# 24 matmuls ahead of the first routed rows of a mixture-of-experts kernel

## The chip, the core and the metric

The kernel runs on one core of one Trainium2 chip. Its time is the device time of one execution, in microseconds (us). The core has five engines that run their own instruction streams and meet only through semaphores: TensorE (PE; its weight loads are listed apart as PEld), VectorE (DVE), ScalarE (ACT), GpSimd (POOL) and SyncE (SP). An engine's sequencer, which reads the stream, loads registers and issues instructions, has rows of its own (PEldq is TensorE's).

## What is computed

The reference has two parts. The first is a cross-attention-like layer on 4 batches of 512 tokens: queries and keys of a context, their similarities, the sigmoid of the largest 30% of each row, made symmetric, mixed with the layer norm of the input and added to it. The second is a mixture of 8 experts on the layer norm of that result, with the 2048 tokens as rows:

```
probs = softmax(x @ router_w.T); top_w, top_i = top_k(probs, 2); top_w /= sum(top_w)
expert_ffn(x) = bitlinear(up * square(relu(gate)), down_w)      # gate, up = bitlinear(x, gate_w), bitlinear(x, up_w)
out = sum over the experts e of combine[:, e] * expert_ffn_e(x)
```

A bitlinear rounds the weights to -1, 0 and 1 with one scale for a matrix, and the activations to 8 bits with one scale for a row, and multiplies. H is 512 and the inner width 1024.

## The kernel before, in words

The kernel computes the experts only for the tokens that chose them. After the attention part and the router it sorts the 4096 pairs of token and expert by expert into slots; 128 slots are a tile, and there are 39 tiles (TILES), each of a single expert. Tables say which expert a tile has (tab_i), in which of four places in SBUF its weights lie, and which tokens its rows are (tile_tokens).

What sets the order of work is written out by hand: each engine has one function whose instructions run in program order, and a wait on a semaphore holds up all that is behind it on that engine.

Around the change the order is this. VectorE makes one-hot matrices of the slots (place_hot, token_hot, L1202 to L1211) and signals s_hot. It then makes the tables (L1214 to L1227) and signals s_tables (L1228). TensorE in the meantime multiplies the one-hots (L606), which gives the tokens of every tile; VectorE turns this into tile_tokens (L1233 to L1236) and signals s_tokens. POOL then issues the gathers (L467), indirect DMAs that bring 128 token rows each from DRAM: four at once, and each later one when TensorE and VectorE have read the rows of four tiles before.

TensorE waits for s_tables (L614). The call that ends in L666 (its rows have the line L664) then loads 18 words (PAIRS) into registers of TensorE's sequencer, one for each pair of tiles from the third on, and asserts the bounds of each. Then come rows_T(0), rows_T(1), gate_up(0), rows_T(2), gate_up(1), act_T(0) and the loop over the pairs.

- rows_T(i) (L619): waits for the gather of tile i and for ScalarE's copy of the tile before, and transposes the rows into bank 4 with 4 small matmuls (L623).
- gate_up(i) (L628): waits for the expert's weights and for the copy of tile i's transposed rows; two halves of 8 matmuls each, 128x128 by 128x512 in bf16 (L639), into banks 0 to 3.
- act_T(i) (L645, L649) transposes the quantised activations, and down(i) (L653, L659) multiplies them, 8 matmuls into bank 6 or 7.

ScalarE works in this order: copy_xT(0) and copy_xT(1) (L842), squares(0), copy_xT(2), sign, squares(1), copy_T(0), sign, sign, and then tile by tile copy_xT, squares, copy_T and scale_y. squares(i) reads each half of gate_up (L818, L822). A sign (L811) finishes one of the last three weight matrices. VectorE multiplies the squares with the other product (L1265) and quantises (L1272 to L1282). POOL adds the scaled rows of a tile to the output by an indirect DMA (L475), each after the one before has landed. SyncE loads the experts' rounded weights (L387, L396).

bank[7] is also read by weight_scale, for the last time in L1192; bank[6] is first written in this phase by down(0).

Of the kernel before, what the change touches and what calls it, by code (L numbers as in the profile page):

```python
# [53 lines left out]
def build(nc, x, ctxT, wqT, wkT, gamma, routerT, gateT, upT, downT, out):  # L54
# [25 lines left out]
    STAGES = 3  # L80
    ROWS_AHEAD = 4
    EXPERTS_IN = 4
    ARENA = 13392
    SIM_SCALE = 1.0 / (float((D // 4) ** 0.5) * 4)

# [9 lines left out]
    with ctx:  # L95
        def sb(name, shape, dt=F32):
            return ctx.enter_context(nc.sbuf_tensor(name, shape, dt))

        def sem(name):
            return ctx.enter_context(nc.semaphore(name))  # L100

        bank = [ctx.enter_context(nc.psum_tensor(f"bank{i}", [P, 512], F32)) for i in range(8)]


        arena_w = sb("arena_w", [P, EXPERTS_IN * MATS * WLEN], BF16)
        w_out = [sb(f"w_out{s}", [P, WLEN], I16) for s in range(STAGES)]
        w_junk = sb("w_junk", [P, WLEN], I8)
        arena = sb("arena", [P, ARENA], F32)
        ident_f = sb("ident_f", [P, P])
        ident_b = sb("ident_b", [P, P], BF16)  # L110
        tri_b = sb("tri_b", [P, P], BF16)
        ones_b = sb("ones_b", [P, P], BF16)
# [53 lines left out]
        hm = sb("hm", [P, 4, RT])  # L166
        stage_at = (EXPERTS_IN * MATS - 2 * STAGES) * WLEN
        stage = [arena_w[:, stage_at + 2 * s * WLEN:stage_at + 2 * (s + 1) * WLEN].bitcast(F32) for s in range(STAGES)]
# [5 lines left out]
        def carve(n):  # L174
            o = used[0]
            used[0] += n
            assert used[0] <= ARENA, used[0]
            return arena[:, o:o + n]
# [56 lines left out]
        place_hot = carve(PAIRED * P // 2).bitcast(BF16).rearrange("p (n q) -> p n q", n=PAIRED)  # L235
# [48 lines left out]
        s_clipped = [sem(f"weights_clipped{s}") for s in range(STAGES)]  # L284
        s_kept = [sem(f"rounded_weights_kept{s}") for s in range(STAGES)]
        s_zeroed = sem("spare_rows_zeroed")
        s_tables = sem("tile_tables")
        s_gate_up_in = sem("experts_gate_up_expanded")
        s_down_in = sem("experts_down_expanded")
# [48 lines left out]
        SLOT_A, EXPERT_A, EXPERT_B, SLOT_B = 1, 4, 32, 256  # L338
        assert E == 8 and EXPERTS_IN == 4


        @block.sync
        def _(sp):
# [32 lines left out]
            def kept(k):  # L376
                s, turn = place_of(k)
                sp.wait_ge(s_kept[s], 16 * turn + 16)

            def gate_up_in(e):  # L380
                if e:
                    sp.wait_ge(s_gate_up_in, 32 * e)
                for m in range(2):
                    k = e * MATS + m
                    kept(k)
                    o = ((e % EXPERTS_IN) * MATS + m) * WLEN
                    sp.dma_start(slot_w[:, o:o + WLEN], w_dram[k, :, :]).then_inc(s_gate_up_in, 16)  # L387

            def down_in(e):
# [4 lines left out]
                for half in range(2):  # L394
                    o = ((e % EXPERTS_IN) * MATS + 2) * WLEN + half * WLEN // 2
                    sp.dma_start(slot_w[:, o:o + WLEN // 2],  # L396
# [6 lines left out]
            for s in range(STAGES):  # L403
                sp.wait_ge(s_w8[s], LAST_TURN[s])
            for e in range(2, EXPERTS_IN):
                gate_up_in(e)
# [86 lines left out]
        def _(pe):  # L493
# [13 lines left out]
            with pe.Fori(0, B // 2) as b2:  # L507
# [5 lines left out]
                for u in range(2):  # L513
                    b = 2 * b2 + u
                    pe.wait_ge(s_qk_copied, 2 * b + 2)
                    for t in range(RT):
                        pe.wait_ge(s_sim_copied, RT * b + t + 1)
                        nc.tensor.matmul(bank[4 + t % 2][:, :], q_sb[u][:, t * P:(t + 1) * P], k_sb[u],
                                         start=True, stop=True).then_inc(s_sim, 1)
# [59 lines left out]
            for b in range(B):  # L579
                transposes(b, 0)  # L580
                for t in range(RT):
# [3 lines left out]
                    if t:  # L585
# [6 lines left out]
                             start=True, stop=False)  # L592
            for s in range(1, TT):
                nc.tensor.matmul(rank_bank[:, s * E:rows], ones_b[:, :],
                                 m_b[:, 0:TT - s, :].rearrange("p t e -> p (t e)"),
                                 start=False, stop=(s == TT - 1))
            for t in range(TT):
                last = nc.tensor.matmul(rank_bank[:, rows:rows + E], ones_b[:, :], m_b[:, t, :],
                                        start=(t == 0), stop=(t == TT - 1))
# [5 lines left out]
            for n in range(PAIRED):  # L605
                last = nc.tensor.matmul(bank[2][:, 0:2 * TILES], place_hot[:, n, :],  # L606
                                        token_hot[:, n, :, :].rearrange("p w i -> p (w i)"),
                                        start=(n == 0), stop=(n == PAIRED - 1))
# [10 lines left out]
            def rows_T(i):  # L619
                pe.wait_ge(s_xr_in[i % ROWS_AHEAD], 16 * (i // ROWS_AHEAD) + 16)  # L620
                pe.wait_ge(s_xt_copied, i)
                for k in range(KH):
                    last = nc.tensor.transpose(xT_bank[:, k * P:(k + 1) * P],  # L623
                                               xr[i % ROWS_AHEAD][:, k * P:(k + 1) * P],
                                               ident_b[:, :])
                last.then_inc(s_xt, 1)
# [26 lines left out]
            def down(i, par, e, unit=1):  # L653
# [10 lines left out]
            words = nc.values_load_multi_w_load_instructions(  # L664
                pair_words[0:1, 0, 0:PAIRS], engines=[mybir.EngineType.PE], min_val=0,
                max_val=EXPERTS_IN * SLOT_B - 1, bass_reorder=False)[1]  # L666
            rows_T(0)
            rows_T(1)
            gate_up(0, 0, expert(0))
# [681 lines left out]
```

## Time and profile before

| | us |
|---|---|
| median of 3 runs | 583.4 |
| lowest, highest run | 579.86, 586.77 |
| the profiled execution: time | 579.64 |
| its span (first to last instruction) | 577.9 |
| PE busy | 358.3 (62%) |
| DVE busy | 447.4 (77%) |
| ACT busy | 376.9 (65%) |
| POOL busy | 135.9 (24%) |

The page cuts the span into 40 slices of 14.4 us. A digit is the busy share of a slice in tenths, and PEclk is the clock that TensorE was granted, in tenths of full speed: 5 is 1.2 GHz and 9 or more is 2.4 GHz.

```profile
PE   5910000000367467388512769999999999999971
PEclk9965555555587787779755799999999999999997
```

The attention part reaches to slice 16, normalising, sorting and the tables to slice 22, and the experts' tiles take the rest. Start times are in us from the span's start. In a row of the order of time, what stands in brackets is how long the engine was idle ahead of it, and what ended that.

### The profile page before, as it was taken

How to read it: one execution, taken by the hardware profiler on the slowest of the kernel's cores; microseconds unless marked ns; L12 is line 12 of the kernel's file. 1: busy time of each engine (PE TensorE's matmuls, PEld its weight loads, DVE VectorE, ACT ScalarE, POOL GpSimd, SP SyncE). 2: the span in 40 equal slices, each digit the busy share in tenths (PEclk: the TensorE clock that was granted, in tenths of full speed). 3: DMA queues.
4: the chain of work that ended last, by engine and by line, in shares of the span. 5: the costliest groups of instructions: out<-in, count | busy, mean ns of one | idle time of the engine just before them, and what ended most of it. 6: DMA issues, size and time to landing. Idle time of an engine off the chain costs nothing. (4 is left out here: it accounts for less than half of the span.)

```text
span 577.9 us, 8338 instructions
## 1 busy us (share of the span) xinstructions
PE 358.3 (62%) x1956; PEld 194.4 (34%) x1982; DVE 447.4 (77%) x1110; ACT 376.9 (65%) x444; POOL 135.9 (24%) x126
## 2 busy tenths in 40 slices
PE   5910000000367467388512769999999999999971
PEld 2300000000144244256311325555554455555530
DVE  1899998989778879756785458888888888888860
ACT  3656557754456956755792697777777777778750
POOL 3000110100011011000023124444445454454322
PEclk9965555555587787779755799999999999999997
DMA  6956999997468978995047648567677544544342
GB/s 194 407 235 238 388 429 414 407 425 314 145 211 327 383 279 336 381 397 231 1 149 262 262 198 218 140 201 152 192 183 210 99 71 77 83 60 80 37 54 38
DMA packets 25141, 128.70 MB, mean 223 GB/s; under 512 B 3152, under 2 KB 3408, under 8 KB 16912
## 3 DMA queue, kind: packets, MB, share of 16 engines
q1 hardware_dynamic: 11328, 80.89, 36.3%
q0 software_dynamic: 11664, 43.14, 28.7%
q10 hardware_dynamic: 2112, 4.19, 2.0%
q8 instruction: 20, 0.33, 0.2%
q14 instruction: 17, 0.14, 0.1%
HBM read 86.10 MB, written 42.12 MB: 222 GB/s over the span
## 5 line engine op out<-in xcount | busy, mean ns | idle before, releaser
L639 PE MATMUL bank<-arena_w,arena 128*128 x610 | 142.9, 384 | 4.9 <-DVE arena L1265 2.9
L703 ACT ACTIVATE w_junk<-arena_w 128x4096 int8<-128x4096 f32 x24 | 86.7, 3613 | 57.3 <-DMA arena_w<-downT_in 23.5
L475 POOL DMA_INDIRECT out<-arena,tile_tokens x39 | 68.8, 1764 | 116.3 <-DMA out<-arena,tile_tokens 91.4
L639 PEld LDWEIGHTS bank<-arena_w,arena 128*128 128x128 bf16 x624 | 60.3, 99 | 71.3 <-issue 9.0
L1265 DVE TENSOR_TENSOR arena<-bank,arena 128x512 f32<-128x512 f32 x78 | 53.6, 687 | 37.0 <-ACT arena L822 36.9
L451 POOL DMA_DIRECT2D rounded_weights<-w_out x24 | 19.1, 796 | 246.9 <-DVE w_out L948 233.5
L818 ACT ACTIVATE arena<-bank 128x512 f32<-128x512 f32 x78 | 46.6, 598 | 41.3 <-PE bank L639 41.3
L659 PE MATMUL bank<-arena_w,arena 128*128 x300 | 71.2, 379 | 1.3 <-issue 0.7
L503 PE MATMUL bank<-abs_part,ones_f 128*128 (+1 forms) x48 | 11.6, 311 | 89.6 <-ACT w_junk L703 73.0
L999 DVE TENSOR_SCALAR_CACHE_REDUCE arena<-arena_w,now 128x512 f32<-128x512 f32 x80 | 54.6, 740 | 0.2
L822 ACT ACTIVATE arena<-arena 128x512 f32<-128x512 f32 x78 | 49.2, 631 | 2.5
L1272 DVE TENSOR_REDUCE arena<-arena 128x1 f32<-128x1024 f32 x39 | 47.6, 1220 | 4.0
L711 ACT ACTIVATE w_out<-arena_w,wscale 128x4096 int16<-128x4096 f32 x12 | 44.2, 3700 | 9.6 <-DVE wscale L933 6.8
L467 POOL DMA_INDIRECT arena<-token_rows,tile_tokens x39 | 40.7, 1043 | 37.9 <-DVEq L1237 16.1
L537 PE MATMUL bank<-arena 128*128 (+1 forms) x32 | 24.6, 940 | 34.3 <-DVEq L1077 34.3
L503 PEld LDWEIGHTS bank<-abs_part,ones_f 128*128 128x128 f32 x48 | 10.8, 272 | 93.8 <-issue 90.3
L828 ACT COPY arena<-bank 128x1024 bf16<-128x1024 bf16 x39 | 38.8, 995 | 3.3 <-PE bank L649 3.3
L659 PEld LDWEIGHTS bank<-arena_w,arena 128*128 128x128 bf16 x312 | 29.1, 98 | 28.8 <-issue 1.8
L836 ACT ACTIVATE arena<-bank,arena 128x512 f32<-128x512 f32 x39 | 26.9, 689 | 16.3 <-DMA out<-arena,tile_tokens 11.7
L941 DVE TENSOR_SCALAR w_out<-arena_w,wscale 128x4096 int16<-128x4096 f32 x12 | 28.2, 2351 | 3.7 <-DMA rounded_weights<-w_out 3.3
L1276 DVE TENSOR_SCALAR arena<-arena 128x1024 f32<-128x1024 f32 x39 | 29.8, 764 | 1.4
L842 ACT COPY arena<-bank 128x512 bf16<-128x512 bf16 x39 | 22.5, 577 | 11.0 <-PE bank L623 11.0
(208 smaller groups left out, 590.1 us busy)
## 6 DMA issues: line engine op xcount, KB each, us to landing
rounded_weights<-w_out POOLq DMA_DIRECT2D x24, 1024.0 KB, 10.8
arena_w<-gateT_in SPq DMA_DIRECT2D x8, 2048.0 KB, 9.2
arena_w<-upT_in SPq DMA_DIRECT2D x8, 2048.0 KB, 11.0
arena_w<-downT_in SPq DMA_DIRECT2D x8, 2048.0 KB, 11.6
arena_w<-rounded_weights SPq DMA_DIRECT2D x16, 1024.0 KB, 8.3
arena_w<-rounded_weights SPq DMA_DIRECT2D x16, 512.0 KB, 7.2
arena<-x_in SPq DMA_DIRECT2D x4, 1024.0 KB, 8.1
out<-arena ACTq DMA_DIRECT2D x4, 1024.0 KB, 8.7
```

Source lines behind the costliest of these rows:

```text
L467: pool.indirect_dma_start(xr_f[i % ROWS_AHEAD], None, rows_dram[:, :], bass.IndirectOffsetOnAxis(ap=tile_tokens[:, i:i + 1], axis=0)).then ...
L475: pool.indirect_dma_start(sums[:, :], bass.IndirectOffsetOnAxis(ap=tile_tokens[:, i:i + 1], axis=0), y_sb[i % 2], None, compute_op=ALU.add ...
L639: last = nc.tensor.matmul(bank[2 * hf + m][:, :], xT[par][:, k, :], slot_w[:, bass.ds(at + (m * WLEN + k * I + hf * 512), 512)], start=(k ...
L659: last = nc.tensor.matmul(bank[6 + par][:, :], aT[par][:, k, :], slot_w[:, bass.ds(at + (2 * WLEN + k * H), H)], start=(k == 0), stop=(k = ...
L703: nc.scalar.activation(into, stage[s], ACT.Abs, accum_out=abs_part[:, bass.ds(k, 1)]).then_inc(s_abs, 1)
L711: nc.scalar.activation(w_out[s][:, :], stage[s], ACT.Copy, scale=wscale[:, bass.ds(k, 1)]).then_inc(s_w8[s], 1)
L818: nc.scalar.activation(relu_sb[hf], bank[2 * hf][:, :], ACT.Relu).then_inc(s_act_order, 1)
L822: nc.scalar.activation(sq_sb[hf], relu_sb[hf], ACT.Square).then_inc(s_sq, 1)
L828: nc.scalar.copy(aT[par].rearrange("p k n -> p (k n)"), bank[5][:, :].bitcast(BF16)).then_inc(s_at_copied, 1)
L999: chain.note(V.tensor_scalar(junk[i % RT], sim[:, i, :], now[:, 0, i:i + 1], None, ALU.is_gt, ALU.add, accum_out=now[:, 1, i:i + 1]))
L1265: V.tensor_tensor(act_sb[:, hf * 512:(hf + 1) * 512], bank[2 * hf + 1][:, :], sq_sb[hf], ALU.mult).then_inc(s_act, 1)
L1272: chain(V.tensor_reduce(top, act_sb, AX.X, ALU.max, apply_absolute_value=True))
```

## The change

A constant WARM = 24 and a semaphore s_warm, for which nobody waits, are added. On TensorE, between the register loads and rows_T(0), 24 matmuls of 128x128 (ones_b) by 128x512 (the first four columns of place_hot) in bf16 are written alternately to banks 6 and 7, each as a complete sum of its own. Nobody reads the results.

```
+    WARM = 24
...
+        s_warm = sem("warming_matmuls")
...
             words = nc.values_load_multi_w_load_instructions(
                 pair_words[0:1, 0, 0:PAIRS], engines=[mybir.EngineType.PE], min_val=0,
                 max_val=EXPERTS_IN * SLOT_B - 1, bass_reorder=False)[1]
+            for n in range(WARM):
+                nc.tensor.matmul(bank[6 + n % 2][:, :], ones_b[:, :], place_hot[:, 0:4, :].rearrange("p n q -> p (n q)"),
+                                 start=True, stop=True).then_inc(s_warm, 1)
             rows_T(0)
             rows_T(1)
             gate_up(0, 0, expert(0))
```

## Rows read from the trace of the kernel before

**Rows 1.** Stretches, TensorE: us from:to, length, busy (count), clock, DMA share, GB/s.
```profile
307.00:315.00 8.00, 0.00 (x0) 0.50 0.91 331
...
318.60:323.60 5.00, 4.95 (x12) 0.50 1.01 413
323.60:325.00 1.40, 1.40 (x10) 0.95 1.03 413
```

**Rows 2.** Line L664: count, duration ns min/median/max, first and last start.
```profile
L664 PEldq FUSED_REGOPS  x18: 146/146/165, 309.3 to 314.3; - x18
L664 PEldq SEQ_ASSERT  x18: 18/18/28, 309.5 to 314.5; - x18
L664 PEldq TENSOR_LOAD <-pair_words x1: 1812/1812/1812, 307.4 to 307.4; - x1
```

**Rows 3.** Order of time, 308 to 325 us: start, length, engine, line.
```profile
308.61 1.03 POOL L467 DMA_INDIRECT arena<-token_rows,tile_tokens  x1 [16.14 <-DVEq L1237]
...
315.11 0.61 PE L623 MATMUL bank<-ident_b,arena 128*128 128x128 bf16 x4 [8.38 <-DMA arena<-token_rows,tile_tokens]
...
315.75 0.59 ACT L842 COPY arena<-bank 128x512 bf16<-128x512 bf16 x1 [9.55 <-PE bank L623]
316.26 0.95 POOL L467 DMA_INDIRECT arena<-token_rows,tile_tokens  x1 [2.69 <-PE bank L623]
...
317.17 0.61 PE L623 MATMUL bank<-ident_b,arena 128*128 128x128 bf16 x4 [1.46 <-DMA arena<-token_rows,tile_tokens]
...
318.65 5.93 PE L639 MATMUL bank<-arena_w,arena 128*128 x15 [0.87 <-ACT arena L842]
...
321.88 0.60 ACT L818 ACTIVATE arena<-bank 128x512 f32<-128x512 f32 x1 [3.48 <-PE bank L639]
...
324.62 0.60 ACT L818 ACTIVATE arena<-bank 128x512 f32<-128x512 f32 x1 [1.47 <-PE bank L639]
```

**Rows 4.** Line L617, the expert's number for one tile: the sequencer's rows.
```profile
L617 PEldq TENSOR_LOAD <-tab_i x6: 302/321/497, 317.2 to 562.3; - x6
```

**Rows 5.** Order of time: two weight loads of gate_up(0) that follow each other.
```profile
319.51 0.15 PEld L639 LDWEIGHTS bank<-arena_w,arena 128*128 128x128 bf16 x1 [0.28 <-issue]
...
319.93 0.15 PEld L639 LDWEIGHTS bank<-arena_w,arena 128*128 128x128 bf16 x1 [0.28 <-issue]
```

**Rows 6.** The chain that ended last, in order of time: gate_up in the loop.
```profile
349.85 3.45 PE bank L639 x16
```

**Rows 7.** Order of time, TensorE: the rows in which two busy stretches began.
```profile
220.48 5.81 PE L537 MATMUL bank<-arena 128*128 x8 [8.20 <-DVEq L1077]
...
245.99 1.88 PE L570 MATMUL bank<-arena,router_sb 128*8 128x128 f32 x8 [3.44 <-ACT arena L783]
```

**Rows 8.** Stretches, TensorE: columns as in Rows 1, where the clock changed or held.
```profile
224.00:225.00 1.00, 1.00 (x3) 0.62 1.14 469
...
252.00:253.00 1.00, 1.00 (x10) 0.96 0.96 399
...
281.00:282.00 1.00, 0.72 (x5) 1.00 0.00 0
282.00:283.00 1.00, 0.00 (x0) 0.90 0.00 0
...
340.00:342.00 2.00, 0.38 (x4) 1.00 0.53 217
```

**Rows 9.** Order of time, ScalarE to the loop, and a gate_up at full clock.
```profile
326.25 3.62 ACT L811 ACTIVATE w_out<-w_out 128x4096 bf16<-128x4096 int16 x1
...
339.99 0.57 ACT L842 COPY arena<-bank 128x512 bf16<-128x512 bf16 x1
...
342.79 3.62 PE L639 MATMUL bank<-arena_w,arena 128*128 x16 [1.70 <-DVE arena L1265]
...
346.45 0.60 ACT L818 ACTIVATE arena<-bank 128x512 f32<-128x512 f32 x1 [0.45 <-PE bank L639]
```

**Rows 10.** Stretch of the loop over the tiles, TensorE, columns as in Rows 1.
```profile
345.00:557.00 212.00, 208.25 (x1255) 1.00 0.57 125
```

More of the change, by code:

```diff
@@ L82, in build @@
     EXPERTS_IN = 4
+    WARM = 24
     ARENA = 13392
@@ L286, in build @@
         s_zeroed = sem("spare_rows_zeroed")
+        s_warm = sem("warming_matmuls")
         s_tables = sem("tile_tables")
@@ L666, in _ @@
                 max_val=EXPERTS_IN * SLOT_B - 1, bass_reorder=False)[1]
+            for n in range(WARM):
+                nc.tensor.matmul(bank[6 + n % 2][:, :], ones_b[:, :], place_hot[:, 0:4, :].rearrange("p n q -> p (n q)"),
+                                 start=True, stop=True).then_inc(s_warm, 1)
             rows_T(0)
```

## The prediction

> **What bounds the kernel now.** I read the slices of the page first. TensorE's granted clock stands at 5 tenths in slices 21 and 22 (289 to 318 us, the end of the routing) and at 9 (full) from slice 24 to the end of the expert loop. A look at the stretches round the change [rows 1] says the same: from 307 to 315 us TensorE computes nothing at clock 0.50; from 318.6 to 323.6 it is busy without a break, twelve matmuls in 5 us, still at 0.50; only then does the clock rise (0.95 over the next 1.4 us, so it rose near 323.7). The two levels are 1.2 and 2.4 GHz, so the first product of the first tile is run for the most part at half speed. That is what the change is aimed at.
>
> The second view is that of the line just ahead of the new matmuls, L664, which loads 18 words into registers for the loop [rows 2]. It decides the case. TensorE's compute side is idle there, but its sequencer is not: one load of 1.81 us begins at 307.4, and 18 pairs of register operation and assertion follow, the last assertion at 314.5. The wait from 307.4 to 315.1 that looks free in the first view is 7.1 us of sequencer work and some 0.6 us of true waiting.
>
> The third view is the order of time round the first tiles [rows 3]. The first gather is issued at 308.61, and rows_T(0) runs at 315.11, when its rows have landed; ScalarE copies the result 0.64 us after that start; rows_T(1) runs at 317.17, gate_up(0) at 318.65, and ScalarE reads its first half at 321.88 and its second at 324.62. From there ScalarE is busy without a gap up to the copy at 339.99 (copy of tile 2, three sign passes, squares of tile 1) [rows 9], which frees the loop. Then TensorE takes over: from 345 to 557 it is busy 208.25 of 212 us [rows 10]. So whatever moves ScalarE's read at 324.62 moves the end of the kernel one for one, by these two groups.
>
> **The change part by part.** Removed: nothing. Moved: nothing. Added: 24 pairs of weight load and matmul, 128x128 by 128x512 in bf16, and one semaphore that nobody waits for. They read ones_b and the first four columns of place_hot, both complete since the one-hots' signal, and write banks 6 and 7, whose last reader (the weight scales) is ahead of the tables: no wait is added. They stand in program order behind the register work and ahead of rows_T(0).
>
> Start: the last assertion is at 314.5 and the sequencer has nothing left but to issue them, so 314.6. Ends of the range for this term: not before 314.5, and not after 315.1, where rows_T(0) is already seen.
>
> Price of one: the nearest rows are gate_up's own matmuls of the same shape. At the low clock their weight loads follow each other at 319.51 and 319.93, 0.427 us apart [rows 5]; at the full clock 16 take 3.45 us, 0.216 each [rows 6]. How long the low clock lasts into a busy stretch: 5.1 us in rows 1 (318.65 to 323.74); 4.3 us in a stretch that began at 220.48, where the clock averages 0.62 from 224 to 225 and so rose at 224.76; 6.1 us in one that began at 245.99 and rose at 252.08, with lighter matmuls [rows 7, 8]. I take 5.1, as that one has the same matmuls: 12 at 0.427 = 5.1 us, 12 at 0.216 = 2.6 us, together 7.7 us. With 4.3 it is 10 and 14, 7.3 us; with 6.1 it is 14.3 and 9.7, 8.2 us. Bounds from both sides: all 24 at the full clock 5.2 us (excluded, the clock is at 0.50 when they start), all at the low one 10.25 us.
>
> What follows: the fillers end at 314.6 + 7.7 = 322.3 in place of an idle engine at 315.1. rows_T(0) stands behind them and starts at 322.3, 7.2 us late; its rows landed long before. rows_T(1) needs the copy of tile 0: 0.4 us of transposes, 0.6 us of copy and the hand-overs, 1.1 us (in the trace of before it waited longer, for its own gather, and that wait is now gone: the gather has landed). So rows_T(1) at 323.4. From rows_T(1) to gate_up(0)'s first matmul it is 1.48 us (317.17 to 318.65), which is sequencer work again, a load of 0.32 us and the register operations behind it [rows 4], so no clock changes it: 324.9. Then the gain that was meant: gate_up(0) to ScalarE's second read took 5.97 us (318.65 to 324.62); a gate_up at the full clock takes 3.66 (342.79 to 346.45) [rows 9]. So the second read is at 324.9 + 3.66 = 328.5 instead of 324.62.
>
> **Sum:** +7.2 (fillers, against rows_T(0)) - 1.0 (the wait for the second gather that is swallowed: 2.06 us from rows_T(0) to rows_T(1) become 1.1) - 2.3 (gate_up(0) at the full clock) = **+3.9 us**; with the other two rise times +3.5 and +4.4. The rest is priced at nothing, each for a reason: gathers 4 and 5 on POOL wait for rows_T(0) and rows_T(1) and are issued later (gather 4 goes out at 316.26 today) [rows 3], yet tile 4's rows are read only after the copy at 339.99, now 343.9, so over 15 us are left where the first gather took 6.5 from its issue (308.61) to its use (315.11). SP's expert loads wait for nothing of this stretch. VectorE's first product hangs on ScalarE's squares, as before. ScalarE's passes from 325 to 340 all stand behind its second read, so none of them covers the delay. Nothing later has slack to swallow it either: TensorE idles only 3.75 us in the 212 after.
>
> The profiled execution has a span of 577.9 us and a time of 579.64; +3.9 makes 583.5. Its time is 3.8 below the median of the three runs (583.4), which reach from 579.86 to 586.77. Laid on that median the forecast is **587.3 us**, 0.7% more. About 1%, 5.8 us, is what a measurement of this kernel can tell from no change.
>
> **The rivals.**
> *A. The forecast:* as above, +3.5 to +4.4. Chance 0.67.
>
> *B. It works as meant, on the faster side.* The fillers would run from 307.4, end at 315.1 (7.7 us later), and gate_up(0) would start at 318.65 at the full clock, second read at 322.3: -2.3 us, 577.3 against the profile and 581.1 against the median. For it speaks the idle compute side in rows 1. Against it rows 2: the program order puts the register work first and it ends at 314.5. It decides only if the fillers start before some 308. Chance 0.04. Even then it is under 1%.
>
> *C. The clock falls again before gate_up(0), the slower side.* Between the last filler and gate_up(0) are 2.6 us with eight small transposes and nothing else. If the clock is back at 0.50 at 324.9, gate_up(0) takes its 5.97 us as today, and the transposes cost 0.2 more: second read at 322.3 + 1.3 + 1.48 + 5.97 = 331.05, +6.4 us, 589.8 on the median. It decides if the clock falls before some 325. For it: near 282 the clock fell (0.90 from 282 to 283) within 1.2 us of TensorE's last work, after a stretch of transposes and very small matmuls [rows 8]. Against it: from 340 to 342 TensorE was busy for 0.38 us only, with transposes alone, and stayed at 1.00; here dense 512-column matmuls stand right ahead of the gap, as there. Chance 0.14.
> The Trainium skill, "TensorE: Matmul & The Clock Gate", Part 4, says that the full clock doesn't engage for transposes, since they don't count as busy in the same way; by that rule the transposes in the gap hold nothing, which speaks for C and its +6.4, and the row from 340 to 342 shows that a short gap filled with them can still pass without a fall.
>
> *D. The clock doesn't rise during the fillers at all:* 10.25 us, rows_T(0) at 324.85, second read at 333.6, +9.0 us, 592.4. Against it: all three rises came within 6.1 us. Chance 0.04.
>
> *E. The delay is swallowed further on,* or the fillers never hold rows_T(0) up: within a microsecond of now, 583.4. It needs a wait behind 325 that is not of TensorE's or ScalarE's making; the rows leave 3.75 us in all. Chance 0.06. Some 0.05 is left for what I don't see.
>
> **How the numbers follow.** The time is A's, 587.3. A by itself, with the scatter of a median over runs that differ by 7 us, reaches from 584.5 to 590. Taking in C (589.8) and leaving out D above and most of B and E below, the range is **583.8 to 590.5**. Faster by over 1% needs more than twice B's gain: 0.02. Slower by over 1%, beyond 589.2: C, D and a little of A by scatter, 0.20. Within 1%: 0.78.
>
> **What would show it.** Right: in the changed kernel the first filler starts near 314.6, right behind the last assertion, and not near 307.4; the 24 take 7.3 to 8.2 us, about half of them 0.427 us apart and the rest 0.216; rows_T(0) has no wait for its gather any more; gate_up(0) starts near 324.9 at clock 1.00; ScalarE's second read is near 328.5 and the copy of tile 3's rows near 343.9 instead of 339.99; from there each row stands as before, 3.9 us later. Wrong: fillers that start near 307.4 (B), a clock at 0.50 when gate_up(0) starts (C) or a filler stretch of over 9 us (D). If the copy at 339.99 is late by 3.9 and the end is not, the step that failed is the last one, that nothing behind it has slack.

## The result: 0.5% slower, and the profile after

| | before | changed |
|---|---|---|
| median of 17 runs each, us | 583.68 | 586.50 |
| lowest, highest | 579.86, 586.77 | 584.63, 591.68 |
| ratio, 95% interval | | 1.005, 1.0028 to 1.0073 |
| the traced execution: span, us | 577.9 | 583.8 |

The change costs 2.8 us by the medians. The forecast was 3.9 us, 587.3.

The page of the changed kernel: span, TensorE's busy tenths and its clock in 40 slices.

```profile
span 583.8 us, 8385 instructions
...
PE   5910000000449449288414689999999999999971
...
PEclk9965555555687687589756989999999999999996
```

The line of the register work in the changed kernel (count, duration ns min/median/max, first and last start), the answer to [rows 2]:

```profile
L666 PEldq SEQ_ASSERT  x18: 18/18/32, 309.4 to 314.4; - x18
L666 PEldq TENSOR_LOAD <-pair_words x1: 1791/1791/1791, 307.4 to 307.4; - x1
```

The order of time in the changed kernel, the answer to [rows 3]: L670 are the fillers, L625 rows_T, L641 gate_up, L823 ScalarE's reads of its halves, L469 a gather.

```profile
314.49 0.13 PEld L670 LDWEIGHTS bank<-arena,ones_b 128*128 128x128 bf16 x2 [7.99 <-issue]
314.90 6.49 PE L670 MATMUL bank<-arena,ones_b 128*128 128x512 bf16 x23 [8.21 <-issue]
...
321.23 0.38 PE L625 MATMUL bank<-ident_b,arena 128*128 128x128 bf16 x4
...
321.88 0.95 POOL L469 DMA_INDIRECT arena<-token_rows,tile_tokens  x1 [8.35 <-PE bank L625]
...
322.38 0.38 PE L625 MATMUL bank<-ident_b,arena 128*128 128x128 bf16 x4 [0.77 <-ACT arena L847]
...
323.48 3.62 PE L641 MATMUL bank<-arena_w,arena 128*128 x16 [0.72 <-DMA arena_w<-rounded_weights]
325.42 0.60 ACT L823 ACTIVATE arena<-bank 128x512 f32<-128x512 f32 x1 [2.03 <-PE bank L641]
...
327.14 0.60 ACT L823 ACTIVATE arena<-bank 128x512 f32<-128x512 f32 x1 [0.47 <-PE bank L641]
...
342.51 0.57 ACT L847 COPY arena<-bank 128x512 bf16<-128x512 bf16 x1
```

TensorE in stretches of the changed kernel, columns as in [rows 1]:

```profile
314.90:317.60 2.70, 2.70 (x7) 0.50 0.98 360
317.60:321.20 3.60, 3.60 (x18) 0.99 1.02 423
321.20:323.40 2.20, 0.80 (x9) 1.00 1.00 408
323.40:327.10 3.70, 3.62 (x19) 1.00 0.67 270
```

Read together: the first filler comes right behind the last assertion (314.4), as it must by program order, so the idle time ahead of it stays ("issue": the profile shows nobody it waited for; the sequencer was at L666). A trace can lack a matmul's row, and here the first filler's is missing: 24 weight loads are there, from 314.49 on, and 23 matmuls, from 314.90. Counted from the first weight load the fillers take 6.7 us, to 321.2, where rows_T(0) stood at 315.11 before.

The same is true of [rows 3]: gate_up(0) has 16 matmuls, its row there has 15, and its weight loads begin 0.40 us ahead of the row. In the second trace of before, where all 16 are seen, the first matmul stands at its first weight load (319.36). First the first trace, then the second:

```profile
318.25 0.23 PEld L639 LDWEIGHTS bank<-arena_w,arena 128*128 128x128 bf16 x2 [0.73 <-issue]
```

```profile
319.36 0.23 PEld L639 LDWEIGHTS bank<-arena_w,arena 128*128 128x128 bf16 x2 [0.82 <-issue]
319.37 5.61 PE L639 MATMUL bank<-arena_w,arena 128*128 x16 [0.56 <-DMA arena_w<-rounded_weights]
```

So gate_up(0) began at 318.25 in the first trace of before, 1.08 us behind rows_T(1), and took 6.37 us to ScalarE's second read, not 5.97. In the changed kernel it runs at the full clock and takes 3.66. Balance at the second read: 327.14 against 324.62, 2.5 us late. The copy at 342.51 (339.99 before) is late by the same 2.5.

The two spans differ by 5.9 us, though, more than 2.5. What lies between showed only with further traces.

### The profile page after: what moved, and what is told of

Its sections match the earlier page's. It is cut to its first block and busy times, and to the rows that moved or that the text cites. A ratio compares the mean times of both kernels' runs of the same rounds, so it can differ in the third digit from the quotient of the medians.

```text
span 583.8 us, 8385 instructions
## 1 busy us (share of the span) xinstructions
PE 366.3 (63%) x1979; PEld 197.6 (34%) x2006; DVE 447.8 (77%) x1110; ACT 376.7 (65%) x444; POOL 134.3 (23%) x126
## 5 line engine op out<-in xcount | busy, mean ns | idle before, releaser
L641 PE MATMUL bank<-arena_w,arena 128*128 x611 | 143.4, 385 | 6.0 <-DVE arena L1270 3.7
L477 POOL DMA_INDIRECT out<-arena,tile_tokens x39 | 67.2, 1723 | 121.2 <-DMA out<-arena,tile_tokens 84.6
L641 PEld LDWEIGHTS bank<-arena_w,arena 128*128 128x128 bf16 x624 | 60.5, 99 | 72.9 <-issue 10.6
L823 ACT ACTIVATE arena<-bank 128x512 f32<-128x512 f32 x78 | 46.6, 597 | 39.9 <-PE bank L641 39.8
L469 POOL DMA_INDIRECT arena<-token_rows,tile_tokens x39 | 40.7, 1043 | 41.5 <-DVEq L1242 16.1
L505 PEld LDWEIGHTS bank<-abs_part,ones_f 128*128 128x128 f32 x48 | 10.8, 272 | 94.0 <-issue 90.5
## 6 DMA issues: line engine op xcount, KB each, us to landing
rounded_weights<-w_out POOLq DMA_DIRECT2D x24, 1024.0 KB, 10.6
```

The lines of the kernel that those rows point to most:

```text
L469: pool.indirect_dma_start(xr_f[i % ROWS_AHEAD], None, rows_dram[:, :], bass.IndirectOffsetOnAxis(ap=tile_tokens[:, i:i + 1], axis=0)).then ...
L477: pool.indirect_dma_start(sums[:, :], bass.IndirectOffsetOnAxis(ap=tile_tokens[:, i:i + 1], axis=0), y_sb[i % 2], None, compute_op=ALU.add ...
L641: last = nc.tensor.matmul(bank[2 * hf + m][:, :], xT[par][:, k, :], slot_w[:, bass.ds(at + (m * WLEN + k * I + hf * 512), 512)], start=(k ...
L823: nc.scalar.activation(relu_sb[hf], bank[2 * hf][:, :], ACT.Relu).then_inc(s_act_order, 1)
```

## The experiments

Theory T: the fillers stand behind the register work, push rows_T(0) to their own end, win back some 2 us at gate_up(0), and the rest of the kernel passes the balance on one for one; all else that differs between two traces is scatter. Rivals: R1, the fillers also bring on what comes later (spells of half clock, slower adds). R2, the warming gives nothing at gate_up(0). R3, part of a delay is swallowed. R4, it is the fillers and not their place that cost. R5, the register work is on the path before.

All positions in this table are counted from the start of the one-hots' matmuls (304.46 in the first trace of before), since the routing ends up to 4 us apart from trace to trace. "To tile 4" is from the second read to ScalarE's copy of tile 4, "to the end" from there to the end of the span. A ratio is to the runs of before on the same chip.

| kernel | rows_T(0) | second read | to tile 4 | to the end | ratio (95%) |
|---|---|---|---|---|---|
| before, three traces | 10.6, 11.2, 10.7 | 20.2, 20.9, 20.8 | 19.6 each | 233.7, 236.3, 236.6 | |
| changed, three traces | 16.8, 18.1, 18.2 | 22.7, 24.1, 24.2 | 19.6 each | 237.1, 240.5, 238.6 | 1.005; 1.007 (1.0033 to 1.0107) |
| 12 fillers | 15.1 | 21.2 | 19.6 | 236.9 | |
| 48 fillers | 23.3 | 29.3 | 19.6 | 242.0 | 1.0191 (1.0107 to 1.0276) |
| a wait, no fillers | 16.5 | 24.5 | 19.6 | 237.9 | 1.0063 (1.0019 to 1.0107) |
| fillers ahead of the loads | 12.7 | 20.9 | 19.6 | 239.8 | 1.0049 (1.0012 to 1.0086) |
| loads in three parts | 10.3 | 20.1 | 19.8 | 239.6 | 1.0056 (1.0020 to 1.0091) |
| the same, 28 + 4 fillers | 11.2 | 17.3 | 19.7 | 240.2 | 1.0038 (1.0008 to 1.0069) |
| 7 long fillers first, 4 between | 11.2 | 17.6 | 19.6 | 239.0 | 0.9955 (0.9922 to 0.9987) |
| 7 long fillers alone | 10.8 | 20.3 | 19.6 | 234.5 | 0.9960 (0.9930 to 0.9990) |

**The change again, and before again.** No edit.

> The changed kernel once more, for a second trace. In its first trace it is 5.9 us longer than the trace of before: 2.5 at ScalarE's second read of gate_up(0) (327.14 against 324.62), 0.5 more at a gate_up at half clock near 345, 1.8 in the chain of the output adds between 387 and 470, 1.1 in a down at half clock at the end. Theory T (the fillers stand behind the register work, hold rows_T(0) up to their end, and only that delay is systematic): the second read is again 2 to 4.4 us late, according to when the clock rises, and the later parts come out otherwise, as scatter between runs. Rival R1 (the fillers bring on the later clock falls and the slower adds too): the same three parts again, a span near 583.8.

The second read came 3.5 us later than the mean of before's three (24.1 against 20.6), because the clock rose 5.8 us behind the fillers' first weight load and not 3.2; the spell of half clock came again, near 349, and the adds held the middle up by more, the span being 588.4. T's first half holds; of the later parts this run alone tells nothing, so before was traced again too.

> The kernel before once more, for a second trace of it. Five traces of kernels with something added share three things that the one trace of before lacks: a spell of half clock between 341 and 358 (0.46 to 0.65 us), adds that hold tiles 13 to 22 up for 1.3 to 5 us more, and a spell of half clock at the last down (1 us). T (these are scatter between runs, and the trace of before was a favourable one, as its 579.6 us stand well under the median of 583 to 586): some of them show here too, and the span is 2 to 6 us above 577.9 with ScalarE's second read still within 1.5 us of 324.6. Rival R1 (additions bring them on): none of them here, span within 1 us of 577.9.

> A third trace of the kernel before, with the same two expectations: by T the stretch of tiles 13 to 22 and the spells of half clock come out otherwise each time; by R1 never.

The two further traces of before have spans of 580.9 and 579.7. TensorE in stretches, first the second trace of before, then the third:

```profile
343.90:347.30 3.40, 3.40 (x10) 0.50 0.30 97
562.40:565.80 3.40, 3.04 (x8) 0.51 0.60 82
```

```profile
342.50:345.90 3.40, 3.40 (x10) 0.50 0.28 97
561.00:564.40 3.40, 3.37 (x14) 0.50 0.63 75
```

Both spells of half clock are there without a filler, and the trace of the 7 long fillers alone lacks both. R1 falls for them: the first trace of before happened to lack both, and from tile 4 to the end it is the shortest of all in the table (233.7 us). What is left open is the middle, where the output adds hold tiles 13 to 22 up: from the copy of tile 12 to that of tile 24 before took 72.5, 72.7 and 73.4 us, the changed kernel 74.1, 76.8 and 73.5. Three traces each are too few to say that these differ.

**The dose.** `WARM = 24` becomes 48, and 12.

> 48 fillers instead of 24, same place. T: the further 24 run at the full clock, 0.216 us each, 5.2 us; rows_T(0) starts near 326.4, ScalarE's second read near 332.3, and the time is 5.2 us above that of the change, about 591.7, 1.4% over before. Rival R3 (part of a delay is swallowed behind the first tiles, in the chain of the adds or elsewhere): the second read 5.2 later all the same, but a time that grows by clearly less, 2 to 3 us.

The order of time with 48 fillers:

```profile
315.09 12.93 PE L670 MATMUL bank<-arena,ones_b 128*128 128x512 bf16 x47 [8.28 <-issue]
327.86 0.39 PE L625 MATMUL bank<-ident_b,arena 128*128 128x128 bf16 x4
...
333.81 0.60 ACT L823 ACTIVATE arena<-bank 128x512 f32<-128x512 f32 x1 [0.47 <-PE bank L641]
```

rows_T(0) comes 5.1 us later than in the two traces of 24 with the same rise of the clock (23.3 against 18.1 and 18.2), as T has it (5.2), and the second read 5.1. Against before it is 8.7 us late, 1.5% of the time, and the measured 1.9%, from four runs, has that in its interval. R3 is not borne out: up to tile 4 nothing is swallowed (19.6 us again), and the time lies above what the delay gives, not below. This trace is the longest of the table behind tile 4 (242.0), with half clock from 351 to 358 us and again near 455; whether as many as 48 fillers lengthen that part is not shown by one trace.

> 12 fillers in the place of the change. T: all at 0.427 but for the last, if the clock rises early: they start at 10.4 from the start of the one-hots' matmuls and end at 15.0 to 15.6, rows_T(0) there, 4.5 us late instead of 6.8 to 8.1 with 24 and 13.3 more than now with 48; gate_up(0) at 18; the second read at 21.7 if the clock has risen by then, up to 22.5 if it rises in gate_up(0).

rows_T(0) at 15.1, as expected. The second read at 21.2 is 0.5 earlier than I wrote, since gate_up(0) followed rows_T(1) by 1.2 us and not 1.5. In this one trace the clock rose as the fillers ended, so half of them did the same warming and left 0.5 us of loss at the second read; a later rise would have fallen into gate_up(0).

**A delay without fillers.** TensorE waits ahead of rows_T(0) for passes of ScalarE over data that nobody uses:

```
-            for n in range(WARM):
-                nc.tensor.matmul(bank[6 + n % 2][:, :], ones_b[:, :], ...
+            pe.wait_ge(s_warm, DELAYS)                    # DELAYS = 7
...  on ScalarE, ahead of sign:
+            act.wait_ge(s_tables, 1)
+            act.wait_ge(s_w8[1], LAST_TURN[1])
+            for n in range(DELAYS):
+                act.wait_ge(s_warm, n)
+                nc.scalar.activation(w_junk[:, :].bitcast(BF16), w_out[1][:, 0:WLEN // 2], ACT.Sign).then_inc(s_warm, 1)
```

> No fillers; instead TensorE waits ahead of rows_T(0) for seven passes of the idle ScalarE that nobody reads, which end near 321. So the delay is there and the warming is not. T: the clock is at half when gate_up(0) starts, the second read comes 8.7 us after rows_T(0)'s start, near 329.8, 2.6 us later than with the fillers, and the time is about 5.2 us over before (588.9, 0.9%). Rival R2 (the warming gives nothing at gate_up(0)): second read near 327.1, as with the fillers. Rival R1: the later clock falls and slower adds are missing here, since no fillers run.

The order of time with the wait:

```profile
321.43 0.61 PE L625 MATMUL bank<-ident_b,arena 128*128 128x128 bf16 x4 [14.27 <-ACT w_junk L815]
...
324.30 5.01 PE L641 MATMUL bank<-arena_w,arena 128*128 x15 [0.91 <-DMA arena_w<-rounded_weights]
...
329.35 0.60 ACT L826 ACTIVATE arena<-bank 128x512 f32<-128x512 f32 x1 [0.56 <-PE bank L641]
```

rows_T(0) is near where the fillers put it in the first trace of the change (16.5 and 16.8), and from it to the second read it takes 7.9 us, with the fillers 5.9 to 6.0. The warming is worth 2.0 us here (2.6 expected; the clock rose early in gate_up(0)). R2 falls. The time, 0.63% over before, is what a second read 3.9 us late gives (0.66%).

**The fillers ahead of the loads.** The loop over WARM stands ahead of the call that loads the words.

> The 24 fillers ahead of the register loads instead of behind them, still behind the tables. T: they start at 307.5; the sequencer needs 2.6 us to issue the 48 instructions (314.49 to 317.05 in the changed kernel), so the register work ends near 317.0 and rows_T(0) starts at 317.1, 2 us late instead of 6; gate_up(0) at 319.7. If the clock, up from some 311 on, still stands there, the second read is at 323.4, 1.2 us earlier than before, time 582.5; if it has fallen in the 5 us since the fillers' end, at 325.7, 1.1 us later, 584.8. Rival R4 (the place of the fillers doesn't matter, only that TensorE is busy): second read near 327.1 as in the change.

TensorE in stretches of this kernel; the first is fillers, in the third are rows_T(0) and rows_T(1), gate_up(0) begins at 318.44:

```profile
309.00:312.70 3.70, 3.70 (x18) 1.00 1.00 385
312.70:315.70 3.00, 0.18 (x1) 1.00 0.95 314
315.70:318.50 2.80, 1.23 (x9) 0.51 1.03 426
318.50:322.00 3.50, 3.50 (x9) 0.50 1.02 416
```

The clock rose, stood while TensorE rested for 3 us, and was back at half when the rows came. rows_T(0) was 2.0 us late (12.7), as the sequencer's 2.6 us for the 48 instructions give. The second read was at 20.9, within 0.3 us of before's mean, as written for a fallen clock. So in the trace the place decides where rows_T(0) goes, and R4, which had the second read as late as in the change (22.7 or more in this count), falls there; warming too early is lost. The times alone don't show it: the 0.5% over before is what the change has too, though here the second read accounts for next to nothing of it. The interval begins at 0.12%, and this trace's middle is a long one (75.8 us from tile 12 to 24), but what made the rest is not shown.

**The loads out of the way.** `words_in(first, last)` loads part of the words: 6 ahead of act_T(0), 8 after down(0), 4 ahead of gate_up(3).

> No fillers. The 18 words are loaded in three parts, where TensorE waits anyway: 6 ahead of act_T(0), 8 after down(0), 4 ahead of gate_up(3). T: the register work costs nothing where it stands in before, as the gather lands at 315 anyway, and nothing where it is put: rows_T(0) at 315.1, second read within 1.5 us of 324.6, the same time within 1 us. Rival R5 (the register work is itself on the path in before): rows_T(0) and the second read some 0.5 us earlier.

> As the run with the loads in three parts, and with 28 fillers right behind the one-hots' matmuls, where the sequencer is free now, and 4 more between rows_T(0) and rows_T(1). T: the fillers run from 306.8 to 314.2 to 315.9, rows_T(0) starts between 315.1 and 316, gate_up(0) near 318.7 at the full clock, and the second read is at 322.3, 2.3 us earlier than in before; time 2.3 us (0.4%) under that of the run with the loads in three parts. If the clock falls in spite of the 4, second read near 324.6 and no gain. Rival R4 (it is the presence of the fillers that costs, not their place): second read 2 us or more later than before.

What was expected at the first tile came: 17.3 with fillers, 20.1 without, 2.8 us apart. What I had not expected came at tile 3. The order of time of the kernel with fillers, TensorE (L633 is rows_T(4), L649 gate_up(3)), and then the row of its loads:

```profile
335.86 1.89 PE L669 MATMUL bank<-arena_w,arena 128*128 x8
342.64 0.58 PE L633 MATMUL bank<-ident_b,arena 128*128 128x128 bf16 x4 [4.89 <-issue]
345.49 5.54 PE L649 MATMUL bank<-arena_w,arena 128*128 x16 [2.27 <-issue]
```

```profile
L675 PEldq TENSOR_LOAD <-pair_words x3: 840/1018/3592, 326.6 to 342.7; - x3
```

A load of 8 words took 3.59 us, with the assertions of 8 words behind it, and from the copy of tile 4 to that of tile 5 both kernels take 10.6 to 10.8 us instead of 6.0 to 6.7. That is 4 us of loss, and both times show it (1.0056 and 1.0038); they differ by 1 us where 2.3 were expected, inside their intervals. So the register work costs little where it stood and some 4 us where it was put. R5 has something for it, 0.3 us or more at rows_T(0) (10.3 against 10.6 to 11.2), but at the second read 20.1 lies beside before's 20.2.

**Long fillers, few instructions.** Ahead of the wait for the tables, and of the loads:

```
+            flat_hot = place_hot[:, 0:8, :].rearrange("p n q -> p (n q)")
+            for n in range(7):
+                nc.tensor.matmul(bank[6 + n % 2][:, :], ones_f[:, :], flat_hot.bitcast(F32),
+                                 start=True, stop=True).then_inc(s_warm, 1)
             pe.wait_ge(s_tables, 1)
...
             rows_T(0)
+            for n in range(4):
+                nc.tensor.matmul(bank[6 + n % 2][:, :], ones_b[:, :], flat_hot[:, 0:512],
+                                 start=True, stop=True).then_inc(s_warm, 1)
             rows_T(1)
```

> The kernel before with 7 fillers in f32 (ones_f by 1024 values of place_hot read as 512 f32) right behind the one-hots' matmuls, ahead of the wait for the tables and of the register work, and 4 bf16 fillers between rows_T(0) and rows_T(1). An f32 matmul is two instruction pairs of double length, so the 7 last as long as 28 bf16 ones and cost the sequencer only 14 pairs, 1.5 us at 0.107 each (2.56 us for 24). Counted from the start of the one-hots' matmuls (304.46 in the trace of before): T says that the fillers run from 2.3 to 10.4, the register work ends at 10.4 to 10.9 instead of 10.0, rows_T(0) at 10.7 to 11, gate_up(0) near 14.2 at the full clock, ScalarE's second read at 17.9, where the three traces of before have 20.2, 20.8 and 20.9: 2.7 us earlier, and the time 2.5 us (0.4%) under before. If the clock falls in the gap, second read near 20.5 and the same time. Rival R4 (fillers cost wherever they are): second read at 22 or later.

The order of time with both kinds of fillers (L617 the long ones, L674 the four, L628 rows_T, L644 gate_up):

```profile
308.57 8.02 PE L617 MATMUL bank<-arena,ones_f 128*128 128x512 f32 x14
...
317.71 0.40 PE L628 MATMUL bank<-ident_b,arena 128*128 128x128 bf16 x4 [1.11 <-DMA arena<-token_rows,tile_tokens]
...
318.15 0.81 PE L674 MATMUL bank<-arena,ones_b 128*128 128x512 bf16 x3
319.40 0.40 PE L628 MATMUL bank<-ident_b,arena 128*128 128x128 bf16 x4 [0.43 <-DMA arena<-token_rows,tile_tokens]
...
320.48 3.62 PE L644 MATMUL bank<-arena_w,arena 128*128 x16 [0.68 <-ACT arena L850]
...
324.14 0.60 ACT L826 ACTIVATE arena<-bank 128x512 f32<-128x512 f32 x1 [0.47 <-PE bank L644]
```

Now both rows_T wait for their gathers again, none for a filler, and gate_up(0) has the full clock. The second read is at 17.6, 3.0 us earlier than before's mean, 0.51% of the time; measured is a gain of 0.45% (0.13 to 0.78). This kernel beats both before and the change. Its span is 582.8 all the same, longer than before's first, since the routing ended 2 us later and the part from tile 4 on took 5.3 us more: one trace's span is no measure of a change of this size.

> The change as it was, timed beside the same runs of before as the long fillers. Counted in the same way its second read was at 22.7 and 24.1 in two traces, 2.1 to 3.5 later than the mean of before (20.6). T: 22.5 to 24.5 again, and the time 2 to 3.5 us over before (0.4 to 0.6%), 5 us over the long fillers. R1: more than 5 us over before.

Beside it, in the same session, the changed kernel had 1.007. Its second read was at 24.2, in T's span; the ratio, 4 us, is a little over the 3.5 I wrote, with an interval that holds 2 to 3.5 us. The medians, 590.46 and 584.31, are 6.2 us apart, so the size of the loss is known less well than its sign.

> The kernel with the 7 long f32 fillers, but without the 4 bf16 fillers between rows_T(0) and rows_T(1). In the kernel with both, TensorE's longest rest between the last long filler and gate_up(0) was 1.1 us; here gate_up(0) comes 3.9 us after the long fillers' end and only eight transposes lie between. T6 (the clock has to be held up to gate_up(0), and the 4 do that): the clock falls ahead of or in gate_up(0) in this trace or in part of the runs, second read from 20 to 21 after the start of the one-hots' matmuls where it falls, and a time between before's and that with both. Rival T7 (the transposes hold it as well): second read at 17.6 to 17.9 as with the 4, and the same time, 0.995 to 0.996 of before.

Without the four, TensorE in stretches:

```profile
314.00:316.00 2.00, 1.38 (x5) 1.00 0.86 263
316.00:318.00 2.00, 0.33 (x5) 0.94 0.99 398
318.00:320.00 2.00, 1.53 (x7) 0.50 1.06 441
```

The clock fell just ahead of rows_T(1), at about 317.8, 2.5 us after the last long filler's end and with the four transposes of rows_T(0) in between, and the second read came at 20.3, as T6 has it. Yet the times don't tell the two kernels apart (0.9960 and 0.9955). So how often the clock falls without the four stays open: one trace shows that it can, and the twelve timed runs mean either that it isn't always so or that something else makes up for it. Eight of the other eleven runs had a mean granted clock above the traced one's 0.818 (0.821 to 0.825), which would fit a clock that stayed up in them; that is not shown. Until it is, what the second read gained is seen in the trace of the long fillers with the four, and that this makes up the timed 0.45% is argued, not shown.

## Why the prediction was right, and where its steps were off

**The place** held: the whole forecast hung on [rows 2], and in all three traces of the changed kernel the fillers' weight loads begin right behind the last assertion (314.49 in the first, forecast 314.6). Rival B fell with it.

**The low clock's length in the fillers** varied more than its range. Counted from the first weight load the clock rose after 3.2, 5.8 and 5.8 us, and the 24 took 6.7, 8.0 and 8.0 us, where 7.7 was forecast, between 7.3 and 8.2. The first trace lies below that range, the other two in its upper half. The middle, taken from gate_up(0) in [rows 1], was a good one, though it was itself counted from the second matmul: 5.1 us there are 5.5.

**From rows_T(1) to gate_up(0)** I took 1.48 us from [rows 3]. That was a misreading, by the missing row of a matmul shown with the result: by its weight loads it is 1.08, as in the further traces of before (1.18 and 1.08) at half clock, and 1.10 to 1.20 in the changed kernel at the full one. That the clock doesn't change this step holds. For the same reason gate_up(0) in the first trace took 6.37 us and not 5.97, so the gain at the full clock against that trace is 2.7 us and not 2.3, and the sum of the forecast should have been 3.5.

**rows_T(0) to rows_T(1)** (1.1) came at 1.15. What was off is what it replaces: 2.06 us in [rows 3], but 2.9 and 3.3 in before's other traces, since the second gather landed later there. So the fillers' delay covers more of that wait than the 1.0 us of the sum.

**gate_up(0) at the full clock** took 3.66 us in all three traces, as forecast. Against before's 6.37, 5.65 and 5.73 that is worth 2.0 to 2.7 us. Rival C, the clock falling in the gap, did not come in three traces of the change, whose gaps from the last filler to gate_up(0) were 2.1 to 2.2 us with eight transposes; it did come in those with longer gaps, where the fillers stood earlier. The Trainium skill, "TensorE: Matmul & The Clock Gate", Part 4, says that the full clock doesn't engage for transposes, which don't count as busy in the same way. The run of the long fillers alone is in keeping with it, as the transposes of rows_T(0) did not hold the clock there (0.94 from 316 to 318, 0.50 after), but TensorE also stood idle for most of that stretch, so the run doesn't separate the two. Transposes that follow dense matmuls do run at the full clock: the four of rows_T(0) take 0.38 us in the changed kernel and 0.61 in before.

**One for one** held as far as tile 4: the way from the second read to it is 19.6 us in every kernel with the loads in their place. **"From there each row stands as before"** was wrong as put: the traces part behind tile 4 by up to 8 us, by spells of half clock and by the adds, before's own included.

**The sum**, with the means of three traces each: +6.9 us at rows_T(0) (7.2 forecast), -1.6 for the wait that is covered (-1.0), -2.2 from rows_T(1) to the second read (-2.3), together 3.1 us or 0.53%, against 3.9 forecast and the measured 0.5 and 0.7%. So the term most off is the covered wait, whose price came from the shortest of before's three. The first pair of traces, read by itself, has 2.5 us.

**The median**: 587.3 forecast, 586.5 measured, 0.7% and 0.5%. That it is so close is in part luck: the fillers, the covered wait and gate_up(0) of before each vary from trace to trace by 0.7 to 1.3 us, as much as the whole miss, and the 3.9 us were laid on a median of three runs that differ by 7 us.

## What to carry to other kernels

A wait in which an engine computes nothing may still be full of its sequencer's work: look up the lines ahead of the gap, sequencer rows included, before filling it, and put the filler ahead of that work, with few, long instructions: 24 pairs ahead of the loads put rows_T(0) back by 2 us, 7 long ones (14 pairs) ahead of the wait for the tables did not. In these traces warming paid when it ended as the real work could start, neither past it nor some microseconds ahead. The kernel built that way was 0.45% faster than before, the change 0.5 to 0.7% slower; the kernel without the four last fillers was as fast, so not all of that gain is explained. For a change worth 3 us in 580, compare a landmark inside the trace, counted from a nearby one, over several traces of both kernels.

## What the runs showed that I had not expected

- A register load of 18 words took 1.8 us, one of 6 took 0.84, one of 4 took 1.02 and one of 8 took 3.59; both the one of 8 and the one of 6 ran while TensorE finished a product. What made the one of 8 long was not tried.
- The rise of the clock in the same 24 matmuls came 3.2 us after their first weight load in one trace and 5.8 in two others, so a fixed number of fillers takes from 6.7 to 8.0 us.
- 24 pairs of weight load and matmul took TensorE's sequencer 2.6 us to issue, and when they stood ahead of the loads, those began 2.6 us later.
